# Cross attention: mixing with high and low parts packed in both operands, two mixing groups moved into the next batch, and new orders for three engines

**Profile.** The page is one execution under the profiler, slowest core; times in us unless marked ns, Lnnn a source line. Parts: engine busy times, 40 slices in busy tenths (PEclk is TensorE's granted clock), DMA queues, the critical chain, the costliest instruction groups (busy, mean ns, idle before and its releaser), DMA issues.

```text
span 1225.2 us, 18226 instructions
## 1 busy us (share of the span) xinstructions
PE 1100.6 (90%) x5716; PEld 937.3 (77%) x5717; DVE 810.5 (66%) x1491; ACT 564.2 (46%) x988; POOL 308.9 (25%) x308
## 2 busy tenths in 40 slices
PE   4899999999999999999997789961999999999991
PEld 3688888888888888888876778851788888888881
DVE  5566666676666766666775998957366666466544
ACT  3567555566555665556644232222144444343420
POOL 2533222332223332223322322233011011111100
PEclk9899999999999999999998878865999999999996
DMA  6110111100111101111004100053335565256006
GB/s 258 43 40 6 44 43 43 43 8 35 43 43 43 43 0 43 43 43 43 0 1 146 61 9 0 9 198 107 125 122 214 185 218 214 111 179 232 33 20 223
DMA packets 19443, 101.40 MB, mean 83 GB/s; under 512 B 3344, under 2 KB 3344, under 8 KB 12240
## 3 DMA queue, kind: packets, MB, share of 16 engines
q1 hardware_dynamic: 16288, 90.74, 20.7%
q0 software_dynamic: 3120, 10.23, 2.5%
HBM read 91.78 MB, written 9.18 MB: 82 GB/s over the span
## 4 chain that ended last, share of the span: by engine, by line
PE 78%; DVE 13%; issue 3%; ACT 2%; DMA 2%; POOL 0%; DVEq 0%; SPq 0%; ACTq 0%; POOLq 0%
PE proj L1234 10%; PE proj L1235 10%; PE proj L1236 10%; PE turn L1311 3%; PE gate L1234 3%; PE gate L1235 3%; PE gate L1236 3%; PE up L1236 3%; PE mix L1234 3%; PE up L1235 3%; PE up L1234 3%; PE y_ps L1234 3%; PE y_ps L1236 3%; PE y_ps L1235 3%; PE score L1301 3%
## 5 line engine op out<-in xcount | busy, mean ns | idle before, releaser
L421 POOL TENSOR_TENSOR soft<-soft,row_inv 128x512 f32<-128x512 f32 x128 | 133.2, 1041 | 408.6 <-DVE row_inv L877 408.6
L780 DVE TENSOR_TENSOR w_lo<-w_raw,w_hi 128x2048 fp32r<-128x2048 f32 x46 | 104.0, 2290 | 44.2 <-ACT w_hi L714 38.9
L621 ACT ACTIVATE keys<-proj 64x512 fp32r<-64x512 f32 x128 | 75.8, 592 | 116.3 <-PE proj L1236 114.7
L780 DVE TENSOR_TENSOR keys<-proj,keys 64x512 fp32r<-64x512 f32 x128 | 88.1, 688 | 44.6 <-ACT keys L621 42.2
L714 ACT ACTIVATE w_hi<-w_raw 128x2048 fp32r<-128x2048 f32 x48 | 90.0, 1910 | 51.2 <-PE y_ps L1236 29.3
L626 ACT ACTIVATE soft<-soft,neg_max 128x512 f32<-128x512 f32 x128 | 92.4, 722 | 38.1 <-DVE neg_max L867 35.9
L1234 PE MATMUL proj<-wv_hi,ctx_hi 128*128 128x512 f32 x256 | 104.5, 408 | 0.0
L1234 PE MATMUL proj<-ctx_hi,wk_hi 128*128 128x512 f32 x256 | 100.9, 394 | 0.9 <-ACT qT L598 0.9
L1235 PE MATMUL proj<-ctx_lo,wk_hi 128*128 128x512 f32 x256 | 100.6, 393 | 0.0
L1236 PE MATMUL proj<-wv_hi,ctx_lo 128*128 128x512 f32 x256 | 100.4, 392 | 0.0
L1235 PE MATMUL proj<-wv_lo,ctx_hi 128*128 128x512 f32 x256 | 100.4, 392 | 0.0
(11 more groups left out here) (259 smaller groups left out, 2948.1 us busy)
## 6 DMA issues: line engine op xcount, KB each, us to landing
w_raw<-in_gate_up SPq DMA_DIRECT2D x16, 2048.0 KB, 7.6
ctx_raw<-in_ctxT SPq DMA_DIRECT2D x16, 1024.0 KB, 5.2
w_raw<-in_down SPq DMA_DIRECT2D x16, 1024.0 KB, 4.8
mask_raw<-in_mask SPq DMA_DIRECT2D x32, 128.0 KB, 5.1
w_raw<-results SPq DMA_DIRECT2D x8, 512.0 KB, 7.3
resid<-in_x SPq DMA_DIRECT2D x2, 1024.0 KB, 7.7
l_raw<-in_wk SPq DMA_DIRECT2D x2, 1024.0 KB, 5.9
normed_rows<-xn SPq DMA_DIRECT2D x8, 256.0 KB, 6.6
```

Source lines behind the costliest of these rows:

```text
L421: nc.gpsimd.tensor_tensor(probs[:, j % 4, :], probs[:, j % 4, :], row_inv[:, j:j + 1].to_broadcast([P, KEYS]), ALU.mult).then_inc(p_done, 1)
L621: nc.scalar.activation(keys[own, j, half, :], proj[u % 2][own, :], ACT.Copy).then_inc(kv_hi, 1)
L780: return nc.vector.tensor_tensor(out_lo, whole, hi.bitcast(F32), ALU.subtract)
```

**Old kernel.**

| | before |
|---|---|
| median of 3 runs | 1226.77 us |
| profiled execution, its own time | 1226.94 us |
| span of that execution | 1225.2 us |
| TensorE (PE) busy | 1100.6 us, 90% of the span |
| VectorE (DVE) busy | 810.5 us, 66% |
| ScalarE (ACT) busy | 564.2 us, 46% |
| GpSimd (POOL) busy | 308.9 us, 25% |
| share of PE in the chain that ended last | 78% |

**Computes.**

```python
x = x + _L0_xattn_ref(_layernorm(x, axis=-1), ctx_1024, ctx_1024, mask_BxSxS2_ik1, ...)
x = x + _L0_attn_ref(_layernorm(x, axis=-1), ...)
x = x + _L0_ffn_ref(_layernorm(x, axis=-1), ...)

# in _L0_xattn_ref
    qh = (q @ wq + bq).reshape(bs, -1, N_HEAD, D_K).transpose(0, 2, 1, 3)
    kh = (k @ wk).reshape(bs, -1, N_HEAD, D_K).transpose(0, 2, 1, 3)
    vh = (v @ wv + bv).reshape(bs, -1, N_HEAD, D_K).transpose(0, 2, 1, 3)
    attn = jnp.einsum('bhqd,bhkd->bhqk', qh, kh) / temperature
    m0 = mask[:, None, :, :] == 0
    attn = jnp.where(m0, -jnp.inf, attn)
    attn = jax.nn.softmax(attn, axis=-1)
    attn = jnp.where(m0, 0.0, attn)
    out = jnp.einsum('bhqk,bhkd->bhqd', attn, vh)
    return out.transpose(0, 2, 1, 3).reshape(bs, -1, D_MODEL) @ wf + bf
```

**Change tried.** In the mixing, a pair of heads' values stand with high and low part side by side (64 + 64 columns) as one operand, and its turned probabilities with high and low part side by side (2 x 128 columns) as the other. One matmul gives all four partial products in four quarters of the result; three of them are added afterwards, one copied out of PSUM by ScalarE (`mixed_copied`), the rest by VectorE (`mixed`). A mixing step is now a bank of PSUM with two pairs. The last two steps (A2, A3) and their drains (X2, X3) are done in the next batch, marked with "-". The context is split in two halves (C0, C1), and K0 waits for each of them by itself. The bias of the values is added later (`attended_high`, `attended_rest`). The lists of the three engines have a new order. Left out below: the renamed tiles where they are written, and counts of semaphores.

```diff
-ATTENTION = ["K0", "K1", "O", "S0", "K2", "S1", "S2", "K3", "S3", "T0", "S4", "V0", "T1", "S5", "S6", "T2", "V1",
-             "T3", "V2", "S7", "T4", "T5", "V3", "T6", "T7", "A0", "A1", "A2", "A3"]
-ATTENTION_DVE = ["AT", "K0", "O", "M0", "K1", "R0", "M1", "M2", "K2", "R1", "M3", "M4", "R2", "K3", "T0", "R3", "T1",
-                 "M5", "V0", "R4", "M6", "R5", "T2", "T3", "V1", "M7", "R6", "T4", "T5", "R7", "V2", "V3", "T6", "T7",
-                 "C", "Q", "X0", "X1"]
-ATTENTION_ACT = ["AT", "K0", "K1", "E0", "K2", "E1", "E2", "K3", "E3", "T0", "E4", "T1", "V0", "Q", "E5", "T2", "T3",
-                 "V1", "E6", "T4", "T5", "E7", "V2", "V3", "T6", "T7", "C"]
+ATTENTION = ["K0", "A2-", "K1", "S0", "S1", "A3-", "K2", "K3", "S2", "O", "S3", "V0", "S4", "V1", "T0", "T1", "S5",
+             "S6", "V2", "T2", "T3", "S7", "V3", "T4", "T5", "A0", "T6", "T7", "A1"]
+ATTENTION_DVE = ["K0", "X2-", "M0", "K1", "R0", "X3-", "M1", "L", "K2", "M2", "O", "K3", "M3", "R1", "V0", "R2",
+                 "M4", "M5", "R3", "T0", "R4", "T1", "M6", "V1", "V2", "R5", "M7", "R6", "T2", "T3", "Q", "R7", "V3",
+                 "T4", "T5", "C0", "T6", "X0", "X1", "C1", "T7"]
+ATTENTION_ACT = ["K0", "X2-", "K1", "E0", "X3-", "H", "K2", "E1", "K3", "Q", "V0", "E2", "E3", "T0", "E4", "T1",
+                 "E5", "V1", "V2", "T2", "E6", "T3", "E7", "V3", "T4", "T5", "C0", "T6", "X0", "X1", "T7", "C1"]
...
-            v_hi, v_lo = sa("v_hi", [P, C, D], F32R), sa("v_lo", [P, C, D], F32R)
-            pt_hi, pt_lo = sa("pt_hi", [P, PAIRS, C, P], F32R), sa("pt_lo", [P, PAIRS, C, P], F32R)
+            v_both = sa("v_both", [P, C, PAIRS, 2, 64], F32R)
+            pt_both = sa("pt_both", [P, 2, PAIRS, C, P], F32R)
...
+            partly = sa("partly", [64, 2, 256], F32)
...
+            def mixed_copied(b, bank):
+                act.wait_ge(a_mm, b * 4 + bank + 1)
+                if not (isinstance(b, int) and b == 0 and bank < 2):
+                    act.wait_ge(a_out, b * 8 + bank * 2 - 2)
+                nc.scalar.activation(partly[:, bank % 2, :].rearrange("p (g n) -> p g n", g=2),
+                                     mix[bank % 2][0:64, :].rearrange("p (g l n) -> p g l n", g=2, l=2)[:, :, 1, :],
+                                     ACT.Copy).then_inc(a_copied, 1)
+
+            def attended_high(b):
+                act.wait_ge(a_out, b * 8)
+                for c in range(C):
+                    last = nc.scalar.activation(aT_hi[:, c, :], aT[:, c, :], ACT.Identity, bias=bv_col[:, c:c + 1])
+                last.then_inc(at_hi, 1)
...
-            def context(b):
-                dve.wait_ge(ctx_hi_done, b + 1)
-                rest(ctx_lo[:, :, :], ctx_raw[:, :, :], ctx_hi[:, :, :]).then_inc(ctx_lo_done, 1)
+            def context(b, half):
+                cs = slice(2 * half, 2 * half + 2)
+                dve.wait_ge(ctx_hi_done, b * 2 + half + 1)
+                rest(ctx_lo[:, cs, :], ctx_raw[:, cs, :], ctx_hi[:, cs, :]).then_inc(ctx_lo_done, 1)
...
-            def mixed(b, par, pairbank):
-
-                if at_start(b):
+            def mixed(b, par, bank):
+
+                if at_start(b) and bank == 0:
                     dve.wait_ge(bf_added, NT)
-                dve.wait_ge(a_mm, b * 2 + pairbank + 1)
-                groups = slice(2 * pairbank, 2 * pairbank + 2)
-                got = mix[pairbank][:, :].rearrange("p (g n) -> p g n", g=2)
-                for h in range(4):
-                    rows = slice(32 * h, 32 * h + 32)
-                    last = nc.vector.tensor_tensor(
-                        aT[rows, groups, SEQ * par:SEQ * par + SEQ], got[rows, :, SEQ * h:SEQ * h + SEQ],
-                        bv_col[rows, groups].unsqueeze(2).to_broadcast([32, 2, SEQ]), ALU.add)
-                last.then_inc(a_out, 1)
+                groups, rows = slice(bank // 2 * 2, bank // 2 * 2 + 2), [64 * (bank % 2) + DK * h for h in range(2)]
+                got = mix[bank % 2][:, :].rearrange("p (g l h n) -> p g l h n", g=2, l=2, h=2)
+                dve.wait_ge(a_copied, b * 4 + bank + 1)
+                sums = partly[:, bank % 2, :].rearrange("p (g h n) -> p g h n", g=2, h=2)
+                nc.vector.tensor_tensor(sums, got[0:64, :, 0, :, :], sums, ALU.add).then_inc(a_part, 1)
+                dve.wait_ge(a_part, b * 4 + bank + 1)
+                for h in range(2):
+                    low = got[64 + DK * h:64 + DK * h + DK]
+                    nc.vector.tensor_tensor(aT[rows[h]:rows[h] + DK, groups, SEQ * par:SEQ * par + SEQ], low[:, :, 0, h, :],
+                                            sums[DK * h:DK * h + DK, :, h, :], ALU.add).then_inc(a_out, 1)
+
+            def attended_rest(tile):
+                dve.wait_ge(at_hi, tile + 1)
+                for c in range(C):
+                    last = nc.vector.scalar_tensor_tensor(aT_lo[:, c, :], aT[:, c, :], bv_col[:, c:c + 1],
+                                                          aT_hi[:, c, :].bitcast(F32), ALU.add, ALU.subtract)
+                last.then_inc(at_lo, 1)
...
+            def mixing(b, first, bank):
+
+                if bank == 0:
+                    pe.wait_ge(kv_lo, b * 8 + 8)
+                if not (first and bank < 2):
+                    pe.wait_ge(a_out, b * 8 + 2 * bank - 2)
+                for n, m in enumerate((4 * (bank // 2) + bank % 2, 4 * (bank // 2) + bank % 2 + 2)):
+                    pe.wait_ge(pt_lo_done, b * 8 + m + 1)
+                    for kt in range(C):
+                        last = pe.matmul(mix[bank % 2][:, 256 * n:256 * n + 256],
+                                         v_both[:, kt, m, :, :].rearrange("p l n -> p (l n)"), pt_both[:, :, m, kt, :],
+                                         start=kt == 0, stop=kt == C - 1)
+                last.then_inc(a_mm, 1)
...
+                            if u == 0 and c % 2 == 0:
+                                pe.wait_ge(ctx_lo_done, b * 2 + 1 + c // 2)
...
-                    elif what == "A":
-                        if j == 0:
-                            pe.wait_ge(kv_lo, b * 8 + 8)
-                        if not first and j % 2 == 0:
-                            pe.wait_ge(a_out, b * 2 - 1 + j // 2)
-                        pe.wait_ge(pt_lo_done, b * 8 + 2 * j + 2)
-                        for kt in range(C):
-                            last = split_matmul(mix[j // 2][:, 256 * (j % 2):256 * (j % 2) + 256],
-                                                v_hi[:, kt, P * j:P * j + P], v_lo[:, kt, P * j:P * j + P],
-                                                pt_hi[:, 2 * j:2 * j + 2, kt, :], pt_lo[:, 2 * j:2 * j + 2, kt, :],
-                                                kt == 0, kt == C - 1)
-                        if j % 2:
-                            last.then_inc(a_mm, 1)
+                    elif what == "A" and not (late and first):
+                        mixing(b - late, first, j)
...
+            mixing(B - 1, False, 2)
+            mixing(B - 1, False, 3)
```

More of the change, by code:

```diff
@@ L100, in program @@
             mask_raw = sa("mask_raw", [P, KEYS], I32)
-            mask_add = sa("mask_add", [P, 2, KEYS], F32)
+            mask_add = sa("mask_add", [P, KEYS], F32)
             aT = sa("aT", [P, C, P], F32)
+            partly = sa("partly", [64, 2, 256], F32)
             aT_hi, aT_lo = sa("aT_hi", [P, C, P], F32R), sa("aT_lo", [P, C, P], F32R)
@@ L109, in program @@
             scores, probs = soft[:, 0:2, :], soft[:, 2:6, :]
-            wq_hi, wq_lo = (t[:, 0:C, :, :].rearrange("p j c n -> p j (c n)") for t in (pt_hi, pt_lo))
+            wq_hi, wq_lo = (pt_both[:, n, 0:C, :, :].rearrange("p j c n -> p j (c n)") for n in range(2))
             wq_raw, wk_raw = qT[:, 0:2, :], qT[:, 2:4, :]
@@ L115, in program @@
             xn = soft[:, 4:6, :]
-            xT_hi, xT_lo = [keys[:, :, 0, :], v_hi], [keys[:, :, 1, :], v_lo]
+            second_half = v_both[:, :, :, :, :].rearrange("p k j l n -> p (k j l n)").rearrange("p (l c n) -> p l c n", l=2, c=C)
+            xT_hi, xT_lo = [keys[:, :, 0, :], second_half[:, 0, :, :]], [keys[:, :, 1, :], second_half[:, 1, :, :]]
             proj = [placed(a, "psum", f"proj{n}", [P, 512], F32) for n in range(2)]
@@ L233, in program @@
         r_done, p_done, t_mm, pt_hi_done, pt_lo_done = sem("r_done"), sem("p_done"), sem("t_mm"), sem("pt_hi_done"), sem("pt_lo_done")
-        a_mm, a_out, alive_done = sem("a_mm"), sem("a_out"), sem("alive_done")
+        a_mm, a_part, a_out, alive_done = sem("a_mm"), sem("a_part"), sem("a_out"), sem("alive_done")
+        a_copied = sem("a_copied")
         at_hi, at_lo, o_mm, o_done = sem("at_hi"), sem("at_lo"), sem("o_mm"), sem("o_done")
@@ L317, in load @@
                 else:
-                    sp.wait_ge(ctx_lo_done, b)
+                    sp.wait_ge(ctx_lo_done, b * 2)
                 sp.dma_start(ctx_raw[:, :, :], ctxT[b].rearrange("p (c n) -> p c n", c=C)).then_inc(ctx_in, 16)
@@ L570, in context @@
                     act.wait_ge(kv_mm, b * 8)
```

(65 more changed lines are left out.)

**Forecast.** TensorE was taken to set the attention's pace; 15 boundaries with 2.5 us new waiting against 1.9 us saved give +9 us, less the last batch's 1.9 us and 4 us of small waits: about +3 us, 1230 us, range 1212 to 1244.

**Outcome.** New time over old: 1.0129, so slower.

The changed kernel took 1241.78 us (median of 4 runs, 1238.34 to 1247.81) against 1226.5 us before, a ratio of 1.0129 with a 95% interval of 1.0082 to 1.0175: slower by 1.3%.

The account below looks back on a forecast made before the run.

Parts of the forecast that it names:

- Fewer matmuls save 1.9 us a batch: Attention mixing on TensorE: 48 matmuls of 256 columns become 32, removing 16 x 0.12 = 1.9 us a batch, all on the path.
- Moving two of the four mixing steps into the next batch uncovers the split of the context: At 15 batch boundaries, TensorE stands 3.5 us in K0 against 1.0 us before: 2.5 us of new waiting each.
- Small waits inside a batch: Waits inside attention batches, some 0.3 us each and 4 us in all, that the new order should close.
- The last batch: The last attention batch refills no context tile, so it keeps its whole 1.9 us of saved matmuls.
- The sum of +3 us: Whole kernel: +9 us from 15 batch boundaries, against the last batch's 1.9 us and 4 us of small waits.
- The way to the faster side: Cheaper or overlapping drains let VectorE release K0's second half 1 us sooner per batch: 16 us back, about 1214 us.

**Why the prediction was right in its direction and short in its size.**

The forecast was 1230 us in a range of 1212 to 1244 us, slower more likely than faster; measured were 1241.78 us, with two of the four runs (1244.8 and 1247.81 us) above the range. The direction and the place in the range owe much to luck: the terms that were forecast nearly cancel each other as measured, and what made the kernel slower is a term that was not in the sum, TensorE's clock at half speed behind the new waits.

- **Fewer matmuls save 1.9 us a batch: right.** 256 mixing matmuls less, 0.12 us apart each, are 30.7 us over 16 batches. That the saving is there to be had is shown by the changed kernel with only the context's second half moved ahead of the two drains, on VectorE and ScalarE: 1204.74 us, 1.7% below the kernel before.
- **Moving two of the four mixing steps into the next batch uncovers the split of the context, so that the next batch's first keys (K0) wait in their middle: the wait came, nearly in the forecast size.** I forecast that VectorE would release K0's second half 8.5 us after the last value matmul; it was 8.2 us (389.2 to 397.4 us). The wait that this makes was forecast at 2.5 us more than before per boundary and measured at 1.98 us, 29.7 us in all. The halves of the context (1.22 to 1.31 us) and the drains (about 1.04 us) took what I had worked out. Measured between starts the new standstill is 2.1 us: VectorE was 0.3 us sooner than forecast, and TensorE's work ahead of the wait was 0.1 us longer. What made the wait is mostly the order: with the context's second half ahead of the drains, 0.5 us of the 1.98 us were left. No run put the two mixing steps back, so how much of the wait the move alone makes isn't shown.
- **Small waits inside a batch, 0.3 us each and 4 us in all, would close: misread.** The kernel before had 4.4 us of waits for keys, but 3.0 us of it were one wait in the last batch and 1.4 us were seven waits of 0.2 us. These seven closed; the one in the last batch became 3.3 us. The net is 1.1 us. The last batch, forecast to keep its saved 1.9 us, also gave 2.3 us back in its tail, to a wait for a drain and a longer wait for the output projection's operand.
- **The sum of +3 us failed above all in one step: it priced every matmul at the full clock.** This is the main cause of the measured loss. Behind 12 of 15 waits of 2.0 us the granted clock read 0.66 or 0.67 over 5 us, 20.4 us in the profiled execution, where before it read 1.00 from 60 to 480 us. The sign was there to be read: in the kernel before, the one wait of 3.0 us, in the last batch, was followed by a clock of 0.50 (628 to 630 us). With the wait filled by 8 useless matmuls in each batch but the first, so that K0 went on at the same moment of the batch as in the changed kernel but TensorE was not idle, the kernel took 1228.24 us: the half clock was gone, and what was left over the kernel before, 2.3 us or 0.2%, is close to the +3 us of the forecast. That closeness is luck in part, since errors offset: the wait was priced 7.8 us too high (37.5 against 29.7), the small waits at 2.9 us too much gain, and the last batch lost 2.3 us that were not foreseen. In the unpacked kernel the same thing was brought about by waits alone: 1.5 us in K0 left the clock at 1.00 (1253.2 us), 2.2 us made it fall behind 6 of 15 waits (1272.9 us), and 3.7 us behind all 15 (1311.3 us).
- **The way to the faster side** was a release of K0's second half 1 us sooner in each batch, for 1214 us. It did not happen by itself; the two drains stood ahead of the context's second half and took their 2.1 us. With that half put ahead of them the time was 1204.74 us, since the half clock went with the wait.

The Trainium skill, "TensorE: Matmul & The Clock Gate", section "HAM oscillation — how this bites in real kernels", describes a kernel whose every iteration waits long enough for the clock to drop and so starts each next iteration cold. This case agrees in part: in 12 of 15 batches matmuls of 512 columns after the wait stood 0.42 us apart in place of 0.23 us, but in only two of them from the first matmul on. At 1.7 us for each fall, the forecast would have been 20 us higher with 12 falls and 26 us with 15.

What stays open: what decides between a fall and none at a wait of about 2 us. Waits of 1.96 to 2.01 us were followed by a fall 12 times and by none 3 times in one execution, and in the unpacked kernel waits of 2.21 to 2.28 us by 6 falls and 9 times none. Its length alone doesn't tell.

**What to carry to other kernels.**

When matmuls are taken out of a stretch, ask what that stretch was hiding: here the mixing covered the refill of a tile that exists once, and the work that ends the refill must then stand first in the lists of the engines that make it. The place of one entry in two lists was worth 37 us. A wait on the busiest engine isn't priced by its length: if the engine falls idle in each iteration for as long as here (1.5 us left the clock alone, 2.0 us did not), read the granted clock right behind it, and add what the slower clock costs. A matching sum of work saved and wait added says little until that is done.

**What the runs showed of the hardware that was not expected.**

- In a stage at full clock, an idle stretch of 2.0 us, some 4 us after one of 0.8 us, was followed by some 3.4 us at half clock, in 12 of 15 batches. In ten of them it began only after the engine had gone on and was fully busy, up to 1.5 us later (398.9 to 402.3 us in the one shown), so that it fell on matmuls that had not waited; in two the first matmul after the wait was slow already.
- In the unpacked kernel with waits of 3.7 us the clock behind them read 0.50 over the whole 5 us in 6 of 15 batches, a longer slow stretch than behind any wait of 2 us.
- Idle stretches of 0.8 us, of 1.5 us, and of 0.5 us following one of 0.8 us in the same batch, left the clock at 1.00 in each of 15 batches.
- The time became less steady: four runs of the changed kernel lie within 9.5 us, those of the kernel before within 1.4 us.
- Eight added matmuls of 512 columns a batch made the kernel faster by 13.5 us.
